# Eight-core attention and feed-forward kernel: the two small DMAs that carry each stage's row maxima move from SyncE's queue to ScalarE's

## The chip, the cores and the metric

The kernel runs on one Trainium2 chip with 8 cores. Each core works on one of the 8 batch entries and the cores exchange nothing. The time is device microseconds of the slowest core. Engines are named as the profile names them: PE (TensorE), DVE (VectorE), ACT (ScalarE), POOL (GpSimd), SP (SyncE). SPq is SP's queue of DMA issues.

## The reference, cut to what matters

Per core, x is 1024 tokens by 256 channels. There are 16 heads of 16 channels.

```
xn = layernorm(x) * gamma + beta
q, k, v = heads(xn @ Wq + bq), heads(xn @ Wk + bk), heads(xn @ Wv + bv)
q, k = rope(q), rope(k)
probs = softmax(causal(q @ k^T / 4))
x = layernorm(2 * x + (probs @ v) @ Wo + bo)
r = sigmoid(mix(x, mu_r) @ W_r); kk = square(relu(mix(x, mu_k) @ W_k))
out = layernorm(x + r * (kk @ W_v))
```

`mix` blends each token with the one before it. All 1024 x 1024 scores of a head are computed twice in this kernel: once to find each query's highest score, and once, with that maximum subtracted, to make the softmax weights.

## The kernel before, in words

**Set-up.** The input is normalised, turned, and multiplied by the weights of q and k. After the rotary step each of q and k is split into three bf16 parts (`high`, `middle`, `low`). The parts are written to DRAM (`q_parts`, `k_parts`) by `write_part` and read back by `load_stacks(u, g)` as stacks `q_stack`, `k_stack` of 96 rows, for half u of the tokens and group g of four heads. All of that goes over SP's queue. The stacks of half 1 (3 MB) are loaded from 63.7 us to between 80 and 85 us.

**Stages.** Attention has 12 stages, `STAGES[n] = (t0, t1, g)`: queries of tiles 0 to 3 for head groups 0 to 3 (stages 0 to 3), then tiles 4 and 5 (stages 4 to 7), then tiles 6 and 7 (stages 8 to 11). A stage goes through these steps:

- `max`: PE computes scores into one of three banks (L1047), DVE takes the maximum (L731 on the diagonal, L734 off it).
- `highest`, `split`, `mturn`, `mrow`: DVE splits the negated maxima into three bf16 parts, PE turns them into rows (L1057), DVE copies the rows to `mturn` in SBUF (L772).
- `mwrite` (L498): a DMA of 6 or 12 KB writes `mturn` to DRAM (`max_rows`). It waits for the copy of `mrow`.
- `mload` (L503): a DMA reads them back as three rows beside the queries in `q_stack`. It waits until the write has landed.
- `weights`: PE computes the scores again, now over 99 rows, so that the maximum is subtracted (L1075); ACT takes the exponential from one of three banks (L914). The first `weights` of stage n waits for `mload` n.
- `cut`: POOL zeroes what lies above the diagonal (L608). `pv`: PE multiplies by the values (L1097). `osum`: ACT takes out the sums (L923). `oturn`, `onorm`: PE turns them, DVE divides.

Here `max` m,i is item i of stage m and `weights` i is counted through all stages; stage 0 has `weights` 0 to 10, stage 1 has 11 to 21, stage 2 has 22 to 32. Beside the stages runs the feed-forward part in five pieces (`aturn`, `atT`, `oproj`, `y`, ... `ln2`, `out`).

**What sets the order.** `attention_order` walks once through a list of costs and ready times and returns `STEPS`. Every engine executes the steps that belong to it in the order of `STEPS`, and waits on semaphores. A step is put into the list once its chain is ready by the planner's costs. For `mwrite` and `mload` these are the engine's time and 2.3 us until the transfer counts as landed. An engine's instructions start in order, so a step that waits holds back all that stand behind it on that engine. The lines that ask for the maxima and those that build the chain are

```
if U == FIRST_UNIT[n]:
    pe.wait_ge(s_mload[n], 16)
...
chains.append([free["DVE"], [(("highest", n), "DVE", 0.1), (("split", n), "DVE", 0.5), (("mturn", n), "PE"),
                             (("mrow", n), "DVE", 0.2), (("mwrite", n), "SP", 0.3), (("mload", n), "SP", 0.3)]])
```

## Time and profile before

| what | value |
|---|---|
| time, median of 3 runs | 239.14 us (238.52 to 241.14) |
| profiled execution, span of its slowest core (core 1) | 238.1 us |
| spans of the eight cores | 230.1 to 238.1 us |
| busy share of the span, core 1 | PE 86%, DVE 73%, ACT 47%, POOL 29% |
| chain that ended last, by engine | PE 54%, DVE 25%, DMA 9%, issue 5%, ACT 2%, SPq 2% |
| DMA over the span | 16.58 MB, 68 GB/s to and from HBM |

The page gives no time of the profiled execution beside its span. The span runs from the first to the last instruction of core 1; the median of the runs is 1.0 us above it. The busy shares are means over stretches with different limits: DMA is heavy until after 80 us and nearly idle from 85 us, while ACT has little to do before 60 us.

### The profile page before, as it was taken

To read this page: it belongs to the slowest core of one execution; us is meant where nothing else is said; L and a number is where in the kernel's file an instruction comes from. 1 tells how busy PE (TensorE), PEld (TensorE's weight loads), DVE (VectorE), ACT (ScalarE), POOL (GpSimd) and SP (SyncE) were. 2 spreads that over 40 slices of the span, in tenths; PEclk is the share of its full clock that TensorE was granted. 3 is DMA by queue.
4 is the path that set the end of the run, shared out by engine and by line. 5 is a ranking of instruction groups with operands and counts; after the bars stand their busy time and mean duration, and the time that the engine had idled before them with its cause. 6 is when DMAs were issued, how large, how long until landed. Compare 5 with 4: busy or idle time off the path is not lost.

```text
span 238.1 us, 4422 instructions; the slowest of 8 cores (230.1 to 238.1 us)
## 1 busy us (share of the span) xinstructions
PE 204.2 (86%) x1454; PEld 113.4 (48%) x1454; DVE 173.7 (73%) x548; ACT 111.3 (47%) x218; POOL 70.1 (29%) x100
## 2 busy tenths in 40 slices
PE   7499881997798499799999999999999999979680
PEld 7454431662223155344454456445545666457660
DVE  0675998489968379998998888997887704544833
ACT  2030752153153266383675545666566587633120
POOL 2360629638024135623410202420120302302102
PEclk9857996599659689999999999999999999999677
DMA  5991568997299900000000000000000010100011
GB/s 151 291 199 37 188 211 169 194 216 260 90 176 180 180 8 5 3 5 2 1 5 3 3 0 6 0 3 2 0 5 0 5 45 0 48 0 3 0 44 44
DMA packets 17183, 16.58 MB, mean 70 GB/s; under 512 B 1816, under 2 KB 16649, under 8 KB 17161
## 3 DMA queue, kind: packets, MB, share of 16 engines
q1 hardware_dynamic: 17161, 16.30, 29.0%
q8 instruction: 12, 0.20, 0.4%
q14 instruction: 10, 0.08, 0.1%
HBM read 10.33 MB, written 5.87 MB: 68 GB/s over the span
## 4 chain that ended last, share of the span: by engine, by line
PE 54%; DVE 25%; DMA 9%; issue 5%; ACT 2%; SPq 2%; POOL 2%; POOLq 0%; DVEq 0%; ACTq 0%
PE bank L1097 12%; PE bank L1075 11%; PE bank L1047 10%; PE bank L986 10%; DVE junk L731 5%; DMA max_rows<-mturn 5%; DVE mx L734 4%; PE bank L1144 4%; PE bank L978 2%; DMA x_sb<-in_x 2%; DVE stats L639 2%; DVE mulc L663 1%; DVE rot_k L670 1%; DVE muls L663 1%; DMA q_stack<-max_rows 1%
## 5 line engine op out<-in xcount | busy, mean ns | idle before, releaser
L914 ACT ACTIVATE probs<-bank 128x512 f32<-128x512 f32 (+1 forms) x148 | 76.3, 592 | 43.6 <-PE bank L1075 43.0
L731 DVE CUSTOM_DVE_ANT_0 junk<-bank,causal 128x128 bf16<-128x128 f32 (+3 forms) x128 | 56.3, 485 | 14.6 <-PE bank L1047 14.2
L1047 PE MATMUL bank<-k_stack,q_stack 96*128 96x512 bf16 (+3 forms) x192 | 55.6, 353 | 2.8 <-DVE mx L731 1.6
L1075 PE MATMUL bank<-q_stack,k_stack 99*128 99x256 bf16 (+3 forms) x288 | 50.3, 284 | 4.3 <-DMA q_stack<-max_rows 3.2
L608 POOL TENSOR_SCALAR_AFFINE_SELECT probs<-probs 128x512 f32<-128x512 f32 x32 | 20.4, 645 | 90.4 <-ACT probs L914 90.4
L1097 PE MATMUL bank<-probs,v_padded 128*32 128x256 f32 (+2 forms) x640 | 45.7, 373 | 1.4 <-POOL probs L608 1.1
L734 DVE TENSOR_REDUCE mx<-bank 128x1 f32<-128x512 f32 x64 | 41.5, 683 | 5.6 <-PE bank L1047 5.6
L1075 PEld LDWEIGHTS bank<-q_stack,k_stack 99*128 99x128 bf16 x288 | 24.0, 99 | 26.4 <-issue 10.4
L1047 PEld LDWEIGHTS bank<-k_stack,q_stack 96*128 96x128 bf16 x192 | 17.9, 103 | 28.8 <-issue 14.7
L1097 PEld LDWEIGHTS bank<-probs,v_padded 128*32 128x32 f32 x640 | 14.3, 109 | 19.7 <-issue 16.7
L986 PE MATMUL bank<-w_v,xnT 128*128 128x256 f32 x32 | 10.7, 465 | 6.8 <-ACT v_padded L876 5.2
L531 POOL TENSOR_SCALAR vare<-mv 128x2 f32<-128x2 f32 (+2 forms) x12 | 2.3, 192 | 42.9 <-DVE mv L644 42.7
L923 ACT ACTIVATE osum<-bank 128x256 f32<-128x256 f32 (+1 forms) x12 | 5.5, 455 | 18.9 <-PE bank L1097 18.9
L834 DVE SCALAR_TENSOR_TENSOR z<-r_sb,bank 128x512 f32<-128x512 f32 (+1 forms) x5 | 2.9, 579 | 13.2 <-PE bank L986 13.2
L986 PEld LDWEIGHTS bank<-w_v,xnT 128*128 128x128 f32 x32 | 6.6, 229 | 10.6 <-issue 7.5
L1144 PE MATMUL bank<-xk,w_kk 128*128 128x256 f32 (+1 forms) x40 | 9.7, 406 | 2.1 <-DVE xk L823 2.1
L978 PE MATMUL bank<-xnT,w_k 128*128 128x512 f32 x16 | 9.6, 758 | 1.1 <-ACT xnT L858 1.1
L731 DVE DVE_READ_ACCUMULATOR2_ANT mx<- 128x1 f32 x128 | 10.5, 82 | 0.0
L1144 PEld LDWEIGHTS bank<-xk,w_kk 128*128 128x128 f32 x40 | 7.9, 245 | 3.0 <-DVE xk L823 2.5
L986 PE MATMUL bank<-w_r,xr 128*128 128x256 f32 x32 | 8.9, 428 | 0.0
L534 POOL TENSOR_TENSOR rdev<-vare,exponent 128x2 f32<-128x2 f32 (+2 forms) x12 | 8.5, 705 | 1.0
L864 ACT ACTIVATE parts_k<-rot_k 128x512 bf16<-128x512 f32 x4 | 2.5, 630 | 12.8 <-DVE rot_k L669 10.6
(93 smaller groups left out, 247.9 us busy)
## 6 DMA issues: line engine op xcount, KB each, us to landing
k_stack<-k_parts SPq DMA_DIRECT2D x8, 384.0 KB, 7.5
k_parts<-parts_k SPq DMA_DIRECT2D x4, 384.0 KB, 7.1
q_parts<-parts_q SPq DMA_DIRECT2D x6, 256.0 KB, 2.3
q_stack<-q_parts SPq DMA_DIRECT2D x8, 192.0 KB, 7.7
x_sb<-in_x SPq DMA_DIRECT2D x2, 512.0 KB, 6.6
k_parts<-parts_k SPq DMA_DIRECT2D x4, 256.0 KB, 4.8
q_stack<-q_parts SPq DMA_DIRECT2D x8, 128.0 KB, 8.1
out<-zo SPq DMA_DIRECT2D x3, 256.0 KB, 2.2
```

The costliest lines, as they stand in the source:

```text
L534: pool.tensor_tensor(rdev[:, n, 0:tiles], vare[:, n, 0:tiles], exponent[:, 0:tiles], ALU.pow)\
L608: pool.affine_select(out=tile, in_=tile, compare_op=ALU.is_ge, fill=0.0, base=0, pattern=[[0, HG], [1, P]], channel_multiplier=-1).then_in ...
L731: ins = dve.tensor_tensor_reduce(junk[:, slot, k * w:(k + 1) * w], scores, causal[:, CH - w:], 1.0, LOWEST, ALU.add, ALU.max, dst)
L734: ins = dve.tensor_reduce(dst, scores, AX.X, ALU.max)
L914: act.activation(probs[:, U % RING, heads[0]:heads[-1] + 1, 0:w], banks[S2_BANKS[i % N2]][:, 0:w * len(heads)] .rearrange("p (h t) -> p h ...
L923: act.activation(osum[:, n % 2, 0:w], banks[ACC][:, 0:w], ACT.Identity).then_inc(s_osum, 1)
L978: ins = pe.matmul(bank[:, :], w_sb[n][:, k, c * P:(c + 1) * P], xnT[:, u, k, :], start=(k == 0), stop=(k == KC - 1))
L986: ins = pe.matmul(bank[:, t * D:(t + 1) * D], src[:, k, t * P:(t + 1) * P], w_sb[w][:, k, :], start=(k == 0), stop=(k == KC - 1))
L1047: ins = pe.matmul(banks[S1_BANKS[slot]][:, k * w:(k + 1) * w], q_st[0:STACK, g * HG + h, t * P:(t + 1) * P], k_st[0:STACK, g * HG + h, hal ...
L1075: ins = pe.matmul(banks[S2_BANKS[i % N2]][:, k * w:(k + 1) * w], k_st[0:STACK + SHIFT, g * HG + h, j * P:(j + 1) * P], q_st[0:STACK + SHIF ...
L1097: ins = pe.matmul(banks[ACC][VW * h:VW * (h + 1), o + part * w:o + (part + 1) * w], v_pad[:, j, g * HG + h, :], probs[:, U % RING, h, part ...
L1144: ins = pe.matmul(bank[:, m * width(e):(m + 1) * width(e)], w_sb["kk"][:, k, m * P:(m + 1) * P], turned(xk, e)[:, k, :], start=(k == 0), s ...
```

## The change

`mwrite` and `mload` are issued from ACT's queue. Their waits and their operands stay as they are. In the planner they count as ACT steps of 0.4 us each (0.3 us on SP before), with the same 2.3 us until they count as landed. Since the planner now books them on ACT, and ACT is busy with exponentials in it, the order of the steps on all engines changes too.

```
-                chain[0] = free[engine] + (2.3 if engine == "SP" else 0.15)
+                chain[0] = free[engine] + (2.3 if engine == "SP" or step[0] in ("mwrite", "mload") else 0.15)
...
-                                             (("mrow", n), "DVE", 0.2), (("mwrite", n), "SP", 0.3), (("mload", n), "SP", 0.3)]])
+                                             (("mrow", n), "DVE", 0.2), (("mwrite", n), "ACT", 0.4), (("mload", n), "ACT", 0.4)]])
...
+                    elif kind == "mwrite":
+                        n = step[1]
+                        t0, t1, g = STAGES[n]
+                        number = SHIFT * HG * (t1 - t0)
+
+                        slot, use = S1_SLOT["mturn", n]
+                        act.wait_ge(s1_read[slot], use + 1)
+                        act.dma_start(m_dram[n, 0:number], mturn[0:number, n % 2, :]).then_inc(s_mwrite[n], 16)
+                    elif kind == "mload":
+                        n = step[1]
+                        t0, t1, g = STAGES[n]
+                        act.wait_ge(s_mwrite[n], 16)
+                        act.dma_start(q_st[STACK:STACK + SHIFT, g * HG:(g + 1) * HG, t0 * P:t1 * P],
+                                     m_dram[n, 0:SHIFT * HG * (t1 - t0)]
+                                     .rearrange("(s h t) n -> s h (t n)", s=SHIFT, h=HG)).then_inc(s_mload[n], 16)
```

The same two branches leave SP's loop. Lines between 499 and 914 shift by 15, so L914 of before (the exponential) is L899 of after, and the two DMAs are L909 and L914 there.

**SP, from the last parts of k to the stacks of half 1.** The rows are the DMAs in the order in which SP issues them.

```order
 L450 DMA k_parts<-parts_k 128x512 x2
-L498 DMA max_rows<-mturn 48x128
-L503 DMA q_stack<-max_rows 3x4x512
 L444 DMA q_parts<-parts_q 128x2x512 x2
 L457 DMA k_stack<-k_parts 96x4x512
```

The last two writes of q's parts no longer stand behind the maxima of stage 0. Further on, the `mwrite` of stage 1 stood behind the stack loads of groups 0 and 1, and its `mload` before those of group 3; after the change SP has nothing between the four groups.

**ACT, from the end of set-up through stage 0.** Before:

```order
L869 ACTIVATE parts_q<-rest_q 128x512 x2
L914 ACTIVATE probs<-bank 128x512 x4
L914 ACTIVATE probs<-bank 128x384 x4
L914 ACTIVATE probs<-bank 128x2x256 x2
L914 ACTIVATE probs<-bank 128x4x128
```

Now:

```order
L854 ACTIVATE parts_q<-rest_q 128x512 x2
L909 DMA max_rows<-mturn 48x128
L914 DMA q_stack<-max_rows 3x4x512
L899 ACTIVATE probs<-bank 128x512 x4
L899 ACTIVATE probs<-bank 128x384 x2
L909 DMA max_rows<-mturn 48x128
L899 ACTIVATE probs<-bank 128x384 x2
L899 ACTIVATE probs<-bank 128x2x256 x2
L914 DMA q_stack<-max_rows 3x4x512
L899 ACTIVATE probs<-bank 128x4x128
```

The `mwrite` of stage 1 stands behind the sixth exponential of stage 0 and its `mload` behind the tenth of eleven.

**PE, from the end of stage 0 to the first scores of stage 1.** Row L1057 is `mturn` of stage 2, the row L1075 128x512 x2 behind it begins with the first `weights` of stage 1. Before:

```order
L1047 MATMUL bank<-k_stack,q_stack 128x384 x2
L1097 MATMUL bank<-probs,v_padded 32x256 x4
L1047 MATMUL bank<-k_stack,q_stack 128x512
L1097 MATMUL bank<-probs,v_padded 32x128 x4
L1057 MATMUL bank<-ident,mparts 48x128
L1047 MATMUL bank<-k_stack,q_stack 128x512
L1075 MATMUL bank<-q_stack,k_stack 128x512 x2
```

Now:

```order
L1047 MATMUL bank<-k_stack,q_stack 128x384
L1097 MATMUL bank<-probs,v_padded 32x256 x4
L1047 MATMUL bank<-k_stack,q_stack 128x384
L1047 MATMUL bank<-k_stack,q_stack 128x512
L1097 MATMUL bank<-probs,v_padded 32x128 x4
L1057 MATMUL bank<-ident,mparts 48x128
L1075 MATMUL bank<-q_stack,k_stack 128x512 x2
```

The work ahead of stage 1's first scores is the same but for one `max` item, which now follows them.

## Rows read from the trace of the kernel before

**Rows 1.** The page, 40 equal slices of core 1's span (5.95 us each).

```profile
PEclk9857996599659689999999999999999999999677
DMA  5991568997299900000000000000000010100011
```

**Rows 2.** Waits, core 1: total us, times, longest.

```profile
ACT probs L914 <- PE bank L1075: 43.0, 37, 7.5
...
ACT osum L923 <- PE bank L1097: 18.9, 11, 4.0
...
PEld bank L1075 <- ACT probs L914: 7.0, 23, 0.5
...
PE bank L1075 <- DMA q_stack<-max_rows: 3.2, 1, 3.2
```

**Rows 3.** Chain that ended last, 67 to 81 us: start, us, what.

```profile
67.75 9.55 DMA max_rows<-mturn
77.31 3.31 DMA q_stack<-max_rows
```

**Rows 4.** Timeline of SP's queue, core 1: start, us, instruction.

```profile
60.59 0.97 SPq L444 DMA_DIRECT2D q_parts<-parts_q  x2
...
67.75 0.42 SPq L498 DMA_DIRECT2D max_rows<-mturn  x1
68.21 0.42 SPq L457 DMA_DIRECT2D k_stack<-k_parts  x1
...
77.31 0.71 SPq L503 DMA_DIRECT2D q_stack<-max_rows  x1
...
92.50 0.32 SPq L498 DMA_DIRECT2D max_rows<-mturn  x1
```

**Rows 5.** Stretches: length; busy PE, PEld, DVE, ACT, POOL; clock, DMA share, GB/s.

```profile
75.00:80.00 5.00, 1.81 (x19) 0.63 (x19) 2.99 (x11) 0.79 (x2) 3.37 (x4) 0.86 1.01 170
80.00:85.00 5.00, 4.33 (x13) 2.25 (x14) 2.00 (x5) 2.66 (x5) 0.63 (x1) 0.50 0.69 143
90.00:100.00 10.00, 9.72 (x101) 4.64 (x100) 9.90 (x25) 5.79 (x13) 6.42 (x8) 1.00 0.02 5
120.00:200.00 80.00, 78.92 (x694) 43.09 (x694) 61.79 (x185) 50.66 (x99) 12.63 (x20) 1.00 0.02 6
```

**Rows 6.** Core 5: PE's first `weights` of stage 1, and `mwrite` of stage 3.

```profile
77.59 0.61 PE L1075 MATMUL bank<-q_stack,k_stack 99*128 99x512 bf16 x2 [1.04 <-DMA q_stack<-max_rows]
...
88.52 0.32 SPq L498 DMA_DIRECT2D max_rows<-mturn  x1
```

**Rows 7.** Spans of three cores.

```profile
core 1: 238.1 us, clock 0.902
...
core 5: 234.7 us, clock 0.921
...
core 7: 236.1 us, clock 0.928
```

**Rows 8.** The two DMAs: ns min/median/max of issue, and write to landing.

```profile
L498 SPq DMA_DIRECT2D max_rows<-mturn x12: 295/298/420, 58.4 to 185.6; - x12
...
DMA to landing us min/median/max: 1.4/3.0/9.6
...
L503 SPq DMA_DIRECT2D q_stack<-max_rows x12: 707/708/728, 59.8 to 186.9; - x12
```

**Rows 9.** Timeline of ACT, core 1: exponentials of stages 0 and 1.

```profile
67.70 0.87 ACT L914 ACTIVATE probs<-bank 128x384 f32<-128x384 f32 x2 [0.26 <-PE bank L1075]
...
73.62 1.57 ACT L914 ACTIVATE probs<-bank 128x512 f32<-128x512 f32 x3 [3.93 <-PE bank L1075]
...
85.91 2.73 ACT L914 ACTIVATE probs<-bank 128x384 f32<-128x384 f32 x6 [1.23 <-PE bank L1075]
```

**Rows 10.** POOL's last part of q in half 1, and PE's first `weights` of stage 2.

```profile
56.66 2.27 POOL L551 TENSOR_TENSOR parts_q<-rest_q,parts_q 128x512 bf16<-128x512 f32 x2 [0.56 <-ACT parts_q L869]
...
90.99 0.39 PE L1075 MATMUL bank<-q_stack,k_stack 99*128 99x512 bf16 x1
```

More of the change, by code:

```diff
@@ L490, in _ @@
                         load_stacks(*step[1:])
-                    elif kind == "mwrite":
-                        n = step[1]
-                        t0, t1, g = STAGES[n]
-                        number = SHIFT * HG * (t1 - t0)
-                        slot, use = S1_SLOT["mturn", n]
-                        sp.wait_ge(s1_read[slot], use + 1)
-                        sp.dma_start(m_dram[n, 0:number], mturn[0:number, n % 2, :]).then_inc(s_mwrite[n], 16)
-                    elif kind == "mload":
-                        n = step[1]
-                        t0, t1, g = STAGES[n]
-                        sp.wait_ge(s_mwrite[n], 16)
-                        sp.dma_start(q_st[STACK:STACK + SHIFT, g * HG:(g + 1) * HG, t0 * P:t1 * P],
-                                     m_dram[n, 0:SHIFT * HG * (t1 - t0)]
-                                     .rearrange("(s h t) n -> s h (t n)", s=SHIFT, h=HG)).then_inc(s_mload[n], 16)
                     elif kind == "out":
```

## The prediction, made before the result was known

> **What bounds the kernel now.** I first read the clock and DMA slices of the page [rows 1] to find where the kernel is disturbed: after set-up the granted clock falls twice, to 6 and 5 tenths in slices 11 and 12 (60 to 71 us) and to 6 and 8 in slices 14 and 15 (77 to 89 us), and the DMA engines are 9 tenths busy in slices 12 to 14. From slice 15 on DMA is idle, and from 16 the clock is full until the tail. The stretches [rows 5] then say what limits which part. From 120 to 200 us PE is busy 78.92 of 80 us: there the sum of PE's work is the time. From 90 to 100 us DVE is busy 9.90 of 10 us: it takes the maxima and sets the pace. Between 75 and 85 us nobody works at full rate: PE 1.81 of 5 and then 4.33 of 5 at clock 0.50, DVE 2.99 and 2.00 of 5. This is the one hole in the attention part that a DMA makes, and the waits name it [rows 2]: PE waited 3.2 us, once, for `q_stack<-max_rows`, the `mload` of stage 1.
>
> The chain [rows 3] shows why. The `mwrite` of stage 1 was issued at 67.75 us and landed after 9.55 us; `mload` followed at 77.31 and took 3.31 us, so PE started at about 80.7. Twelve such writes took 1.4 us at best and 3.0 in the median [rows 8]. This one is a 12 KB transfer on the queue that had just been given the stack loads of groups 0 and 1, and loads went on behind it [rows 4]. All eight cores have this hole. On core 5 it is 1.04 us [rows 6]. The other end matters too: what a core loses here it does not win back, because DVE and then PE are full behind it. Core 1, with the long wait, ends at 238.1 us; core 5 at 234.7 [rows 7].
>
> **Part 1, `mwrite` of stage 1 leaves SP's queue.** Its place on ACT is behind the sixth exponential of stage 0. In the trace the sixth and seventh are the pair that starts at 67.70 us and ends at 68.57, so the sixth ends near 68.2 [rows 9]; the row copy of DVE is done before that, since SP issued the write at 67.75 without a wait for it [rows 4]. So it goes out at about 68.3, half a microsecond later than now. What it takes from there is not shown: the trace has no DMA on a second queue while SP's is full. The bounds are 1.4 us and 9.55 us [rows 3, 8]. I take 3.0, the median of the row, since all it moves is 48 rows of 256 bytes, and others of its kind, most of them on an empty queue, took that or less. The row that speaks for the short side is on core 1 itself: `mload`, also small, took only 3.31 us from 77.31 while the loads of group 2 were in flight [rows 3].
>
> The Trainium skill bears on this twice. The page "DMA: Bandwidth & Descriptors", section "Queues, rings and completion order", says that SP and ACT each own a ring on each DMA engine and that an engine goes round its rings packet by packet; by that the write passes the stack loads, as I take it. The same page, "Issuing engines are not separate DMA queues", says that DMAs from different engines run on the same 16 DMA engines and interleave, and that issuing on several saves only the sequencer's time; read strictly, the 9.55 us stay and the hole with them, which is the first rival below.
>
> `mload` of stage 1 stands behind the tenth exponential of stage 0. The eighth of them started at 73.62 [rows 9], behind a `pv` that now comes later in PE's order, so the tenth ends between 73.2 and 74.7. With 3.31 us to land [rows 3] the rows are there between 76.5 and 78.0. PE came to the first scores of stage 1 at 80.67 - 3.21 = 77.46 and now comes there one `max` item earlier or at the same time. The wait of 3.2 us goes but for 0 to 0.6 us. This decides at a latency of the write of about 5.5 us: later than that, ACT itself waits for it in front of `mload`.
>
> What is late next: behind the hole PE had clock 0.50 for 5 us, and from the first `weights` of stage 1 to the `mwrite` of stage 3 core 1 took 92.50 - 80.67 = 11.8 us, while core 5, with full clock behind its short wait, took 88.52 - 77.59 = 10.9 us [rows 3, 4, 6]. Without the hole the clock has no reason to fall at 80 us, so 0.9 us more comes back. It cannot be much more, since DVE needs its time there: it idled 5.0 of the 10 us from 75 to 85, and that is all there is to win before it is full from 90 us on [rows 5]. Gain of core 1: 3.2 + 0.9 = **4.1 us**, span 234.0. The other slow cores bound the metric: core 5 loses only 1.0 us here and would end at 233.7; core 7 starts from 236.1 [rows 7] and has a hole as long as core 1's. So the slowest core ends at about 234.0, and the 4.1 us count in full.
>
> **Part 2, SP is free.** The last two writes of q for half 1 were issued at 60.59 us behind `mload` of stage 0 [rows 4]; POOL had the last part ready at 58.93 [rows 10]. They and all stack loads start 1 to 2 us earlier, and group 3's loads no longer stand behind a blocked `mload`. No stage waits for a stack in the trace, so this is worth nothing, and costs nothing: the stacks are needed later than they land in either order.
>
> **Part 3, what ACT pays.** Each stage puts one write and one load on ACT. On SP their issue took 0.298 and 0.708 us [rows 8], 1.01 us per stage. Stage 0's pair stands before the first exponential, where ACT waited 7.5 us for PE [rows 2], and is free. The other 11 stages are 11.1 us of ACT's sequencer. ACT is busy 50.66 of 80 us in the PE-bound part [rows 5] and in all waits 43.0 us for scores and 18.9 us for `osum` [rows 2], so the room is there. What is not hidden is the case where PE needs a bank that ACT has not read yet. Bounds: 0 (every issue falls into ACT's waiting) and 11.1 us (every one on the path). PE's weight loads waited on the exponential 23 times out of 148, for 7.0 us in all [rows 2]: 11.1 x 23/148 = 1.7 us is an upper estimate if an issue falls at random, since a weight load that waits often still runs ahead of PE; ACT has 2% of the chain, which gives 0.2 us. I take **1.0 us**.
>
> Of the waits that come with the DMAs, those on `mrow` are met: in stage 3 the copy is done by 92.50 [rows 4], and ACT reaches the place behind the third exponential of stage 2, whose first scores start at 90.99 [rows 10], some 2 us later than that start. Those on the write are met as well, with four or more exponentials between the two. One `mload` is late: that of stage 2 stands behind the last exponential of stage 1, which ends at 88.6 [rows 9]. It lands 1.4 to 3.3 us later, at 90.0 to 91.9, and PE wants it at 90.99 [rows 10]: 0 to 0.9 us, I take **0.3**. In the later stages `mload` stands ahead of exponentials of the stage before it, and four or more groups of PE work lie between.
>
> **Part 4, the new order.** PE's, DVE's and ACT's work is the same in sum. Piece 1 of the feed-forward part moves towards the end: its `kproj` to `z` now stand among the last exponentials. DVE is busy only 61.79 of the 80 us up to 200 us [rows 5], so what it gets later it can take beside PE; I set this at 0, with -1 to +2 us as bounds.
>
> **Sum.** 239.14 - 4.1 + 1.0 + 0.3 = **236.3 us**, ratio 0.988. The profiled span of 238.1 would become 235.3; I leave the 1.0 us between span and median as it is.
>
> **Rivals.**
> First, the write is no faster: it shares the DMA engines with the stack loads and lands at 77.3 as before. PE's wait stays. ACT is held in front of `mload` from 74 to 77.3, with the last exponential of stage 0 behind it, which PE and `osum` wait for, but that ends within the wait for `mload`. Then 239.14 + 1.3 = 240.4 us. For it: both queues end on the same engines, busy at a share of 1.01 [rows 5]. Against it: the small `mload` of 3.31 us.
>
> Second, slower: the transfers of ACT's queue wait for all that SP has issued. SP now issues the four groups without a stop, so `mload`, issued at 77.3, stands behind group 3 too. DMA is busy for 0.69 of the 5 us from 80 [rows 5], so the last load ends near 83.4, and up to 2 us earlier with part 2; with its own time `mload` lands 1.5 to 4 us later than at 80.6. I take 3: 239.14 + 3.0 + 1.3 = 243.4 us. This needs a write that takes more than 5.5 us and a load that does not overtake, as it did in the trace.
>
> Third, the gain comes, and ACT gives it back: if half of the 11.1 us reach PE, since the stage's exponentials run in rows without a gap (six in 2.73 us [rows 9]) and each issue makes a hole in them, 239.14 - 4.1 + 5.5 + 0.3 = 240.8 us.
>
> Fourth, more comes back: no cost on ACT and none at stage 2, and the clock stays up over the whole stretch: 239.14 - 5.0 = 234.1 us.
>
> **How the numbers follow.** Forecast as summed: 0.45. More gain 0.10. Third rival 0.20, spread from 237.5 to 241.5. First rival 0.12, second 0.07. The remaining 0.06 is the new order doing harm or good beyond its bounds. A difference of 1% (2.4 us) is about what a measurement here can tell from none, so faster means below 236.7, slower above 241.5. Of the forecast, 0.38 lies below 236.7; with the fourth rival and 0.01 of the rest that is 0.49. Slower is the second rival, the end of the third and some of the rest: 0.14. Between: 0.37. The range from 233.5 to 241.5 leaves out the second rival and the ends.
>
> **What would show it.** In the trace after: the `mwrite` of stage 1, issued on ACT near 68 us, lands in 2 to 5 us while the stacks load; PE's wait for `q_stack<-max_rows` at 77 us is under 1 us and the clock between 80 and 85 us is 1.00; the `mwrite` of stage 3 comes about 4 us earlier on core 1; PE's busy time in the 80 us of the PE-bound part stays at 78 or more. The forecast is wrong if that write still takes 9 us, if PE's waits on L899 rise by more than 2 us, or if the hole moves to stage 2, where `mload` is late by more than 1 us.

## The result, and the profile after

The changed kernel is slower. It took 247.39 and 246.09 us, against a median of 240.77 us of the kernel before measured beside it (238.52 to 241.14): a ratio of **1.0262, 95% interval 1.0172 to 1.0353**. (Runs in which the cores of a die were slower at a lower granted clock, three of the changed kernel's five, are left out, here and in all medians below.) Forecast were 236.3 us and a range of 233.5 to 241.5. The profiled execution took 247.39 us; its slowest core is core 3, with a span of 245.6 us. That core is shown, where nothing else is said.

The clock and DMA slices, which answer to [rows 1], are 6.14 us each:

```profile
PEclk9959996795559597999999999999799999999778
DMA  5991759996999000000000000000000010010001
```

The clock is low in slices 10 to 12, 14 and 16, between 55 and 98 us. That is the part in which it fell before too, but it is low for longer: from 55 to 100 us the granted clock was 0.70 on this core and 0.70 to 0.81 on the eight, before 0.77 to 0.85. It is also low in one slice of a part that was full before: slice 29, at 172 to 178 us. The stretches say the same; the first three and the fourth answer to [rows 5], and the columns are the same (length; busy PE, PEld, DVE, ACT, POOL; clock, DMA share, GB/s):

```profile
75.00:80.00 5.00, 1.79 (x20) 0.56 (x19) 2.65 (x13) 0.95 (x2) 1.61 (x2) 0.99 0.82 132
80.00:85.00 5.00, 4.68 (x14) 2.22 (x15) 2.61 (x8) 3.31 (x7) 1.92 (x3) 0.50 0.03 6
90.00:100.00 10.00, 8.56 (x75) 4.67 (x67) 8.97 (x22) 5.83 (x12) 3.37 (x5) 0.83 0.01 3
120.00:200.00 80.00, 76.25 (x686) 39.34 (x689) 62.85 (x191) 49.34 (x97) 12.74 (x21) 0.98 0.02 6
160.00:180.00 20.00, 17.61 (x144) 7.86 (x137) 14.14 (x42) 10.27 (x20) 2.51 (x4) 0.91 0.01 3
```

For the last row the kernel before had, on core 1:

```profile
160.00:180.00 20.00, 19.86 (x160) 10.38 (x159) 16.94 (x48) 12.10 (x23) 2.31 (x3) 1.00 0.01 2
```

PE is busy 1.79 us between 75 and 80 us, where it was 1.81: the hole is still there. From 90 to 100 us PE and DVE both lost a microsecond. And in the part where PE's work is the time, PE is busy 76.25 of 80 us instead of 78.92; 2.25 us of that are in the last row, a hole that the kernel before does not have. All eight cores have it (PE busy 17.6 us of the 20).

The chain that ended last has the two DMAs of [rows 3] again, the last two lines here, and ahead of them the write and the load of stage 0 (start, us, what):

```profile
56.64 3.05 DMA max_rows<-mturn
59.71 4.02 DMA q_stack<-max_rows
...
67.55 9.39 DMA max_rows<-mturn
76.96 3.31 DMA q_stack<-max_rows
```

Before, stage 0's write was in the chain of core 1 with less than half of that time, and its load was not in it:

```profile
58.37 1.43 DMA max_rows<-mturn
```

The write of stage 1, alone on ScalarE's queue, took 9.39 us, after 9.55 on SP's. Its time did not come from its own queue. In the 6.7 us from 67.6 us on, the DMA engines worked on one queue only (packets, MB, share of 16 engines; over 100% counts packets that overlap):

```profile
q1 hardware_dynamic: 1269, 1.19, 108.8%
```

```profile
q1 hardware_dynamic: 323, 0.31, 107.0%
q10 hardware_dynamic: 64, 0.01, 7.9%
```

So not one packet of the write ran in those 6.7 us, and then 64 of them ran within 1.7 us. SP's queue, which answers to [rows 4], shows what had been issued ahead of it (start, us, instruction):

```profile
55.40 2.20 SPq L444 DMA_DIRECT2D q_parts<-parts_q  x2
60.17 0.33 SPq L457 DMA_DIRECT2D k_stack<-k_parts  x1
...
67.45 2.21 SPq L461 DMA_DIRECT2D q_stack<-q_parts  x3
```

The transfers of `q_parts` were issued behind stage 0's load before, at 60.59 us on core 1 and 59.17 on core 3; now they go out at 55.40, ahead of stage 0's write at 56.64, and the stack loads follow from 60.17. Stage 0's write took 3.05 us among them and its load 4.02 (e13 and e15 below test this). On core 0 PE waited 3.87 us for that load:

```profile
66.47 0.61 PE L1075 MATMUL bank<-q_stack,k_stack 99*128 99x512 bf16 x1 [3.87 <-DMA q_stack<-max_rows]
```

ScalarE itself, answering to [rows 9]:

```profile
67.55 0.32 ACTq L909 DMA_DIRECT2D max_rows<-mturn  x1
...
76.96 0.72 ACTq L914 DMA_DIRECT2D q_stack<-max_rows  x1
77.72 0.60 ACT L899 ACTIVATE probs<-bank 128x512 f32<-128x512 f32 x1 [3.65 <-DMA max_rows<-mturn]
```

It stood 3.65 us in front of `mload`, and with it the last exponential of stage 0, which PE's `pv` was waiting for. Of PE's rows the first two are the front's hole and the third is the late one:

```profile
79.17 0.43 PE L1097 MATMUL bank<-probs,v_padded 128*32 128x128 f32 x8 [2.97 <-POOL probs L593]
...
80.32 1.04 PE L1075 MATMUL bank<-q_stack,k_stack 99*128 99x512 bf16 x2 [0.56 <-DMA q_stack<-max_rows]
...
175.03 0.41 PE L1110 MATMUL bank<-ident,osum 128*128 128x128 f32 x2 [1.66 <-ACT ka L944]
```

In a row of the waits the hole would read as POOL's. It is the write's: POOL waited for the exponential, and that for the DMA. The issue of the DMAs on ScalarE and the time to landing, answering to [rows 8]:

```profile
L909 ACTq DMA_DIRECT2D max_rows<-mturn x12: 302/302/365, 56.6 to 187.6; - x12
...
DMA to landing us min/median/max: 1.4/2.2/9.4
...
L914 ACTq DMA_DIRECT2D q_stack<-max_rows x12: 712/712/1177, 59.7 to 189.8; - x12
```

### The profile page after: what moved, and what is told of

It reads as the page before. It is cut to its first block, busy times and chain, and to the rows that moved or that the text cites. A ratio compares the mean times of both kernels' runs of the same rounds, so it can differ in the third digit from the quotient of the medians.

```text
span 245.6 us, 4422 instructions; the slowest of 8 cores (241.0 to 245.6 us)
## 1 busy us (share of the span) xinstructions
PE 207.0 (84%) x1454; PEld 112.9 (46%) x1454; DVE 175.3 (71%) x548; ACT 111.9 (46%) x218; POOL 70.0 (28%) x100
## 4 chain that ended last, share of the span: by engine, by line
PE 51%; DVE 22%; DMA 12%; issue 7%; ACT 3%; POOL 2%; SPq 1%; POOLq 0%; ACTq 0%; DVEq 0%
PE bank L1075 13%; PE bank L1097 11%; PE bank L1047 11%; PE bank L986 10%; DMA max_rows<-mturn 5%; DMA x_sb<-in_x 4%; DVE junk L716 4%; PE bank L1144 3%; DMA q_stack<-max_rows 3%; DVE mx L719 2%; DVE mulc L648 2%; DVE muls L648 2%; ACT probs L899 2%; DVE stats L624 2%; PE bank L1110 1%
## 5 line engine op out<-in xcount | busy, mean ns | idle before, releaser
L899 ACT ACTIVATE probs<-bank 128x512 f32<-128x512 f32 (+1 forms) x148 | 77.7, 591 | 60.6 <-PE bank L1075 56.7
L1047 PE MATMUL bank<-k_stack,q_stack 96*128 96x512 bf16 (+3 forms) x192 | 59.0, 372 | 1.8 <-DVE mx L716 0.9
L1075 PE MATMUL bank<-q_stack,k_stack 99*128 99x256 bf16 (+3 forms) x288 | 52.7, 295 | 2.5 <-DMA q_stack<-max_rows 1.8
L1097 PE MATMUL bank<-probs,v_padded 128*32 128x256 f32 (+2 forms) x640 | 46.2, 378 | 3.9 <-POOL probs L593 3.1
L1075 PEld LDWEIGHTS bank<-q_stack,k_stack 99*128 99x128 bf16 x288 | 25.1, 102 | 24.4 <-issue 11.4
L1047 PEld LDWEIGHTS bank<-k_stack,q_stack 96*128 96x128 bf16 x192 | 18.5, 106 | 29.8 <-issue 16.3
L1144 PE MATMUL bank<-xk,w_kk 128*128 128x256 f32 (+1 forms) x40 | 9.1, 378 | 3.3 <-DVE xk L808 2.7
L986 PE MATMUL bank<-w_r,xr 128*128 128x256 f32 x32 | 9.5, 448 | 0.0
L1144 PEld LDWEIGHTS bank<-xk,w_kk 128*128 128x128 f32 x40 | 7.1, 217 | 4.7 <-DVE xk L808 3.4
L624 DVE BATCH_NORM_STATS2 stats<-x_sb 128x6 f32<-128x256 f32 x8 | 2.8, 414 | 7.7 <-DMA x_sb<-in_x 7.7
```

The lines of the kernel that those rows point to most:

```text
L899: act.activation(probs[:, U % RING, heads[0]:heads[-1] + 1, 0:w], banks[S2_BANKS[i % N2]][:, 0:w * len(heads)] .rearrange("p (h t) -> p h ...
L986: ins = pe.matmul(bank[:, t * D:(t + 1) * D], src[:, k, t * P:(t + 1) * P], w_sb[w][:, k, :], start=(k == 0), stop=(k == KC - 1))
L1047: ins = pe.matmul(banks[S1_BANKS[slot]][:, k * w:(k + 1) * w], q_st[0:STACK, g * HG + h, t * P:(t + 1) * P], k_st[0:STACK, g * HG + h, hal ...
L1075: ins = pe.matmul(banks[S2_BANKS[i % N2]][:, k * w:(k + 1) * w], k_st[0:STACK + SHIFT, g * HG + h, j * P:(j + 1) * P], q_st[0:STACK + SHIF ...
L1097: ins = pe.matmul(banks[ACC][VW * h:VW * (h + 1), o + part * w:o + (part + 1) * w], v_pad[:, j, g * HG + h, :], probs[:, U % RING, h, part ...
L1144: ins = pe.matmul(bank[:, m * width(e):(m + 1) * width(e)], w_sb["kk"][:, k, m * P:(m + 1) * P], turned(xk, e)[:, k, :], start=(k == 0), s ...
```

## The experiments

Each ratio is to the kernel before, measured beside it on the same chip, with its 95% interval.

| run | order of steps | maxima DMAs on | second half's stacks | ratio |
|---|---|---|---|---|
| e1 | changed | SP | as they stand | 1.0281 (1.0204 to 1.0359) |
| e2 | before | ScalarE | as they stand | 1.0075 (1.0045 to 1.0105) |
| e3 | before | SP | all behind stage 1's load | 1.0061 (1.0026 to 1.0095) |
| e4 | changed | ScalarE | all behind stage 1's load | 1.0407 (1.0357 to 1.0456) |
| e5 | before | SP | spread | 0.9803 (0.9766 to 0.9840) |
| e6 | changed, relu 0 moved | SP | as they stand | 1.0133 (1.0086 to 1.0179) |
| e7 | changed, turn 3 moved | SP | as they stand | 1.0226 (1.0175 to 1.0276) |
| e8 | changed, feed-forward places of before | SP | as they stand | 1.0695 (1.0651 to 1.0738) |
| e9 | before | ScalarE | spread | 1.0125 (1.0084 to 1.0167) |
| e10 | planned with no charge to ScalarE | ScalarE | as they stand | 1.0203 (1.0160 to 1.0245) |
| e11 | changed | ScalarE | spread | 1.0353 (1.0293 to 1.0413) |
| e12 | changed, both moved | ScalarE | spread | 1.0122 (1.0077 to 1.0167) |
| e13 | before, four loads at once | ScalarE | spread, q_parts held | 1.0053 (1.0012 to 1.0095) |
| e14 | changed, both moved | SP | spread | 0.9792 (0.9745 to 0.9840) |
| e15 | before, four loads at once | ScalarE | spread | 1.0167 (1.0108 to 1.0227) |

### The change in its two halves: e1 and e2

e1 keeps the changed lines of the planner and issues from SP as before; e2 keeps the planner of before and issues from ScalarE:

```diff
 e1, against before
-chain[0] = free[engine] + (2.3 if engine == "SP" else 0.15)
+chain[0] = free[engine] + (2.3 if engine == "SP" or step[0] in ("mwrite", "mload") else 0.15)
-(("mwrite", n), "SP", 0.3), (("mload", n), "SP", 0.3)]])
+(("mwrite", n), "ACT", 0.4), (("mload", n), "ACT", 0.4)]])
 e2, against before
-    sp.dma_start(m_dram[n, 0:number], mturn[0:number, n % 2, :])...
+    act.dma_start(m_dram[n, 0:number], mturn[0:number, n % 2, :])...     (and the load likewise)
```

> The planner's lines of the change alone: the new order of all steps, but both DMAs still issued by SP. Order theory: most of the loss is the order, since pieces of the feed-forward part now stand among the last exponentials and PE's idle time from 160 to 180 us goes with them; then this kernel takes 244 to 246 us against 240.8 before. Queue theory: the loss comes from ACT's queue (its wait for the write in front of the tenth exponential, and the load of stage 0 that collides with SP's transfers); then this kernel stays within 1% of before, 239 to 242 us, and SP's write of stage 1 again takes about 9.5 us.

> The engine alone: the order of before on PE, DVE and POOL, both DMAs issued by ACT at the places they have in that order. Queue theory: 243 to 246 us, with ACT waiting 3 to 4 us for the write of stage 1 and PE behind it. Order theory: within 1% of before, 239 to 242 us. The write of stage 1 should again start to move only when the stack loads issued before it are through, 6 to 7 us after its issue, although its packets are on another queue; a queue served in turn would give 3 us or less.

Measured: 245.53 us for e1 (median of only three runs) and 242.13 for e2, against 240.09. For e1 these medians alone would give 1.0226, inside the interval of the 1.0281 in the table. The order of steps alone makes the whole loss. The move of the two DMAs alone costs 0.75%, and the two prices do not add up in the changed kernel. In e2 the write of stage 1 again took 8.1 to 9.6 us, by core, and ScalarE stood 2.5 to 3.5 us in front of its load. PE has the same row as in the changed kernel, here of e2's core 2, where stage 0's load comes late:

```profile
65.96 1.03 PE L1075 MATMUL bank<-q_stack,k_stack 99*128 99x512 bf16 x2 [3.60 <-DMA q_stack<-max_rows]
```

e1 has the hole at 160 to 180 us too, on all eight cores; core 7, in the columns of the stretches:

```profile
160.00:180.00 20.00, 17.61 (x139) 8.02 (x138) 14.43 (x41) 9.95 (x19) 1.27 (x2) 0.91 0.01 2
```

e2 does not have it: PE is busy 19.83 to 19.87 us there on its eight cores. So the hole belongs to the order.

### What makes the write late: e3, e4 and e5

e3 puts the 16 stack loads of the second half (groups 0 to 3) behind stage 1's load on SP's queue; e4 does so in the changed kernel, by a wait of SP:

```diff
 e3, against before
-for step in STEPS:
+late = [s for s in STEPS if s[0] == "stack"]
+rest = [s for s in STEPS if s[0] != "stack"]
+at = rest.index(("mload", 1)) + 1
+for step in rest[:at] + late + rest[at:]:
 e4, against after
 elif kind == "stack":
+    sp.wait_ge(s_mload[1], 16)
     load_stacks(*step[1:])
```

> The kernel before, with one change in SP's order: the stack loads of half 1 stand behind the write and the load of stage 1's maxima instead of around them. All other engines keep their order. Backlog theory (a small DMA waits for the descriptors of all DMAs issued before it): the write of stage 1 takes 1.4 to 2 us instead of 9.5, PE's wait of 3.2 us at 77 us is gone, and the time is 236 to 237.5 us, which is what the prediction had wanted from the change. Rival: the stacks arrive 4.6 us later and PE waits for them at the first scores of stages 4 to 7, so that the time is 240 us or more.

> The kernel after, where SP waits for the load of stage 1's maxima before it issues the stack loads of half 1. Backlog theory: the write of stage 1 from ACT takes 1.4 to 2 us, ACT's wait of 3.6 us in front of the tenth exponential and PE's 3.9 us wait for the load of stage 0 shrink or go, and the time falls by 4 to 6 us, to 241 to 243. What is left over the 236 to 237.5 of the kernel before with the same edit is the price of ACT's issues and the order, 4 to 6 us. If instead the write were slow because it is issued by ACT, the time stays at 246 to 247.

Measured: 241.76 us for e3 and 249.81 for e4; neither gained, and both missed the time of the backlog theory. e3's time is in its rival's range, but not by the rival's path. SP's queue of e3's core 2 shows why:

```profile
65.00 0.34 SPq L501 DMA_DIRECT2D max_rows<-mturn  x1
66.39 0.71 SPq L506 DMA_DIRECT2D q_stack<-max_rows  x1
...
77.36 0.42 SPq L501 DMA_DIRECT2D max_rows<-mturn  x1
86.06 0.70 SPq L506 DMA_DIRECT2D q_stack<-max_rows  x1
```

Stage 1's write is now short, 1.39 us from its issue to the load's. Stage 2's, with the stacks ahead of it, took 8.70. The hole had moved one stage, and PE paid there:

```profile
88.36 0.61 PE L1078 MATMUL bank<-q_stack,k_stack 99*128 99x512 bf16 x1 [4.67 <-DMA q_stack<-max_rows]
```

e4 has that hole too (PE waits 1.2 to 5.4 us for stage 2's load), and ScalarE's place adds to it: `mload` 1 stands behind exponentials, so SP's stacks came only from 71.56 us on (core 2), and PE waited 2.88 us there for one, up to 4.51 on other cores. e5 therefore spreads the loads so that none is just ahead of a write:

```diff
 e5, against before
-for step in STEPS:
+queue = [s for s in STEPS if s[0] != "stack"]
+for g, behind in ((1, 1), (0, 1), (2, 2), (3, 3)):
+    queue.insert(queue.index(("mload", behind)) + 1, ("stack", 1, g))
+for step in queue:
```

> The kernel before with its own order of steps and every DMA on SP; only the place of the stack loads of the second half of the heads on SP's queue changes: the transfers of the first two stacks of each go behind the load of stage 1's maxima, those of the third behind the load of stage 2's, those of the fourth behind the load of stage 3's. Theory backlog (what costs the maxima's two DMAs their time is the bytes issued just ahead of them, whichever queue they are on; with all stacks behind stage 1's load the 9.4 us only moved to stage 2): no write of maxima takes over 3 us now, TensorE's hole ahead of the twelfth and thirteenth stage's maxima is gone at both places, and the time is 235.5 to 238.5, a ratio of 0.98 to 0.99. Rival A (the stacks are needed early, and arrive too late this way): TensorE waits over 2 us for a q_stack at the first pass of the fourth group, and the time is that of before or above, 240 to 243. Rival B (the front's time is slack that the later stages give back to ScalarE's work): both holes are gone and the time is still 239.5 to 241.

Measured: **234.93 us against 238.85, 0.9803**, the theory's ratio (the time is 0.6 us below its range). SP's queue on core 5, and then the twelve writes' time to landing there:

```profile
65.40 0.33 SPq L501 DMA_DIRECT2D max_rows<-mturn  x1
66.82 0.71 SPq L506 DMA_DIRECT2D q_stack<-max_rows  x1
67.58 0.45 SPq L457 DMA_DIRECT2D k_stack<-k_parts  x1
...
76.53 0.31 SPq L501 DMA_DIRECT2D max_rows<-mturn  x1
78.59 0.71 SPq L506 DMA_DIRECT2D q_stack<-max_rows  x1
```

```profile
DMA to landing us min/median/max: 1.4/1.4/2.0
```

And the stretches of that core, which answer to [rows 5]:

```profile
75.00:80.00 5.00, 4.96 (x39) 2.23 (x32) 4.78 (x17) 3.73 (x8) 3.03 (x4) 1.00 0.40 69
80.00:85.00 5.00, 4.78 (x64) 2.19 (x62) 4.93 (x16) 2.52 (x6) 3.88 (x5) 1.00 0.82 159
```

PE goes from 1.81 to 4.96 busy us, the clock is full, and DVE has hardly any idle time left. The sums of stage 1 are read out at 83.3 us instead of 87.2 (median over the cores), and the last stage's at 203.5 instead of 206.7: 3.2 us of 3.9 reach the end.

### What in the order costs: e6, e7, e8 and e10

Against e1, e6 moves one step in the list and e7 two, the turn of stage 3's maxima and the copy behind it; e8 takes the attention steps from the new order and puts each step of the projection and feed-forward part behind as many `max`, `weights` and `pv` steps as before. e10 is the changed kernel with the planner's charge to ScalarE taken out:

```diff
+STEPS = moved(STEPS, ("relu", 0), ("xr", 0))                                  # e6
+STEPS = moved(moved(STEPS, ("mturn", 3), ("weights", 22)), ("mrow", 3), ("mturn", 3))   # e7
-(("mwrite", n), "ACT", 0.4), (("mload", n), "ACT", 0.4)
+(("mwrite", n), "ACT", 0.0), (("mload", n), "ACT", 0.0)                        # e10
```

> The changed order with its DMAs on SP (as in e1_order_only), with one step moved: the first ScalarE step of the feature map of the first half tile of the feed-forward part (relu 0) stands right behind the TensorE step whose result it reads instead of behind four more exponential steps. Theory one step (the hole of 2 to 3 us at 160 to 180 us, in which the clock also falls to about half, hangs on this one step): TensorE is busy over 19 us of the 20 from 160 on, and the time is 2 to 3.5 us under e1_order_only: 243.5 to 245.5. Rival (the whole feed-forward part stands too late and the hole only opens elsewhere, or costs nothing since ScalarE is what the end waits for): within 1 us of e1_order_only, 246.5 to 248.5.

> The changed order with its DMAs on SP (as in e1_order_only), with TensorE's turn of stage 3's maxima and its two followers put back behind the exponential step behind which they stood before. Theory waits add up: TensorE's wait of 1.3 to 1.45 us for VectorE's maxima at that turn is gone and 1.0 to 1.5 us of the loss of 7 us goes with it, 246.0 +- 0.5. Rival (that wait is a symptom: VectorE's maxima come at the pace of VectorE and the wait moves to the next matmul that needs them): 247 to 248, with the same wait in another row.

> The changed order for the attention steps alone, DMAs on SP; the 100 or so steps of the output projection and the feed-forward part stand where they stood before, counted in steps of maxima, exponentials and value passes. Theory feed (half of the loss arises behind 140 us, from the places of the projection and feed-forward steps): the sums of the eighth to the twelfth stage come no later against e1_order_only's own front than before, and the time is 4 us under e1_order_only, 242.5 to 244.5. Rival front (the loss is made by the attention steps of stages 2 to 5, and what stands behind them only carries it on): 246.5 to 249.

> The change as it is, but for the planner's charge to ScalarE for each maxima DMA: 0.0 us instead of 0.4. The steps then stand nearly as before (61 of the 647 places of the other steps differ, against 482 in the change). Theory charge (the change loses through the order that this charge makes, not through the queue): 241 to 243.5, a ratio of 1.003 to 1.013 like e2_act_only. Rival (any new order from this planner costs some per cent, since the old one was settled on by trials): 245 or more.

**e6** came 1.5% below e1's ratio (1.0133 against 1.0281, three runs each), with intervals that do not meet. In the changed kernel ScalarE's rows are

```profile
172.33 2.06 ACT L899 ACTIVATE probs<-bank 128x512 f32<-128x512 f32 x4 [3.28 <-PE bank L1075]
174.25 0.63 ACT L944 ACTIVATE ka<-bank 128x512 f32<-128x512 f32 x1
```

The relu of piece 0 stood behind four exponentials whose scores came late, and PE could not go on into the bank it reads: the 1.66 us seen above, and then a granted clock of 0.50 from 176 to 178 us. This wait of 1.7 us is there on all eight cores of the changed kernel, e1, e4, e7 and e11, and on none of e6, e12 and e14, in which relu 0 is moved. In e6 the same instruction follows its matmul at once, and the stretch is nearly whole again (core 3):

```profile
168.56 0.60 ACT L954 ACTIVATE ka<-bank 128x512 f32<-128x512 f32 x1 [2.46 <-PE bank L1154]
```

```profile
160.00:180.00 20.00, 19.27 (x168) 9.53 (x160) 16.85 (x50) 11.80 (x24) 1.27 (x2) 1.00 0.01 2
```

**e7** settles nothing: 1.0226 lies 0.5% below e1 but within its interval, and PE's wait that it was to remove is still 1.02 to 1.13 us, after 1.3 to 1.45 in e1; the kernel before has such a wait as well. **e8** missed both expectations and is the slowest of all. Its places, counted by attention steps, make PE wait for DVE where it did not before, 2.45 us at 172.88 us on core 1. It says that a mixture of two orders is a third order, and nothing on where the new one loses. **e10** fell between its expectations: 1.0203. Its interval overlaps that of the changed kernel (1.0172 to 1.0353), so no gain from taking the charge out is shown; it does not meet that of e2 (1.0045 to 1.0105), though only 61 of the 647 places of the other steps differ from before, against 482 in the change. All 61 lie between the first `weights` of stage 0 and the last `cut` of stage 1, where e10 puts `weights` ahead of `max` items of stages 2 to 4. It has no hole at 160 to 180 us (PE busy 19.83 to 19.87 on its eight cores). Its loss is in the front: the sums of stage 2 are read out at 101.7 us, after 99.3 in e2 (medians over the cores), and those of the last stage at 211.9 after 209.9. So a few places in the front cost 1.3% by themselves.

### Do the two causes add up, and what does ScalarE cost: e9, e11 to e15

All of these have the stack loads spread. With the DMAs on ScalarE, SP does not know when a load has been issued, so it waits for its landing. e9 has the order of before, e11 the changed one, e12 the changed one with e6's and e7's moves; e14 is e12 with the DMAs issued from SP, its queue ordered as in e5:

```diff
 e9, against e2, and e11, against after
 elif kind == "stack":
+    sp.wait_ge(s_mload[max(1, step[2])], 16)
     load_stacks(*step[1:])
```

> The order of the kernel before; the two maxima DMAs of each stage issued by ScalarE as in the change; and the stack loads spread as in e5_stacks_spread, each now waiting on SP for the maxima load that it is to stand behind. Theory backlog (the queue is not what counts, the bytes issued just ahead are): the write of stage 1's maxima lands 1.4 to 3 us after its issue on ScalarE's queue too, ScalarE pays under 1 us, and the time is 235 to 237.5, a ratio of 0.98 to 0.99. Rival (the maxima DMAs on ScalarE cost 0.75% by ScalarE's issue time, backlog or not, as e2_act_only against before would have it): 236.5 to 237.5 and no less, with stage 1's write short; the two are told apart by whether this is over e5_stacks_spread's ratio of 0.980 by 0.0075 or by under 0.004.

> The change as it is, its new order and ScalarE's DMAs, with SP's stack loads spread as in e5_stacks_spread. Theory additive (backlog and order are two separate prices): 2% under the changed kernel, 241.5 to 244, a ratio of 1.010 to 1.020. Rival (in the new order the stacks and turns are set otherwise and later holes swallow it, as they did where all stacks stood behind stage 1's load): 246 or more.

> As e11_changed_spread, with the two moves of steps that brought 1.5% and 0.5% each by itself: relu 0 right behind the step that it reads, and the turn of stage 3's maxima where it stood before. Theory additive: a ratio of 0.99 to 1.00 to the kernel before, 237 to 240; the changed order is then paid back in full except for what ScalarE pays. Rival (the gains overlap, because relu 0's hole is there only when the front is late): 241 to 244.

> The changed order with all DMAs on SP, with relu 0 and the turn of stage 3's maxima moved as in e6 and e7 and the stacks spread as in e5. Theory additive (1.028 less 1.5%, less 0.5%, less 2%): 0.984 to 0.992. The changed order then costs 0.5 to 1% more than the old one (0.980) beyond the two steps found. Rival (the spread brings nothing in the changed order, as e11_changed_spread has it with ScalarE's DMAs): 1.003 to 1.012.

Measured: e9 242.28 us (1.0125), e11 247.40 (1.0353), e12 242.69 (1.0122), e14 234.23 (0.9792). The spread that gave 2.0% from SP gave nothing from ScalarE. With both moves the changed order is as fast as the old one, whichever engine issues: e12 equals e9 and e14 equals e5 within the intervals, and e12 lies 2.3% below e11. Two pairs differ in the issuing engine and what hangs on it: e9 and e5 by 3.2%, e12 and e14 by 3.3%. The theories of e9, e11 and e12 failed on this, and e14 came out below its theory's range. e9's core 0 shows the mechanism. ScalarE's rows first:

```profile
67.38 0.31 ACTq L910 DMA_DIRECT2D max_rows<-mturn  x1
...
72.48 0.60 ACT L900 ACTIVATE probs<-bank 128x512 f32<-128x512 f32 x1 [3.45 <-PE bank L1076]
72.71 0.72 ACTq L915 DMA_DIRECT2D q_stack<-max_rows  x1
```

The write landed in 1.3 us, at 68.7. The load was issued 4.0 us later, because it stands behind an exponential that waited 3.45 us for PE. From SP, in e5, it followed its write after 1.39 us on the same core. SP's stacks waited for its landing, and PE for them:

```profile
75.16 0.33 SPq L457 DMA_DIRECT2D k_stack<-k_parts  x1
```

```profile
81.89 0.61 PE L1048 MATMUL bank<-k_stack,q_stack 96*128 96x512 bf16 x1 [4.18 <-DMA q_stack<-q_parts]
```

PE has this wait on all eight cores, 3.98 to 5.28 us.

Could the places be mended by hand? e15 puts the loads of stages 0 to 3 right behind their writes on ScalarE, and e13 also keeps SP from sending the last `q_parts` transfers ahead of stage 0's maxima:

```diff
 e15, against e9
+for early in range(4):
+    STEPS = moved(STEPS, ("mload", early), ("mwrite", early))
 e13, against e15
 if kind == "write":
+    if step[1:] in (("q", 1, 1), ("q", 1, 2)):
+        sp.wait_ge(s_mload[0], 16)
     write_part(*step[1:])
```

> As e9_spread_act (the order of before, maxima DMAs on ScalarE, stacks spread), with what SP's order gave for nothing put back by hand: the loads of the maxima of stages 0 to 3 stand right behind their writes on ScalarE, not behind exponential steps, and SP holds the last two transfers of q_parts until the load of stage 0's maxima is in. Theory place (ScalarE costs because a DMA in its queue stands behind exponentials that wait for TensorE, and because SP, freed, issues bulk ahead of the maxima): 3 us or more of e9_spread_act's loss against e5_stacks_spread of some 7.5 us come back, a ratio of 0.985 to 0.998. Rival price (ScalarE pays in its own time for 24 issues and for two or three waits on a write): 1.005 to 1.015 as before.

> As e13_act_as_sp without SP's hold on the q_parts transfers: these collide again with stage 0's maxima (write 3 to 4.5 us instead of 1.4). Theory place: between e9_spread_act and e13_act_as_sp, 0.5 to 1% above the latter. Rival (stage 0 has slack, its maxima are not what the exponentials wait for): the same as e13_act_as_sp within 0.3%.

Measured: e13 240.60 us (1.0053), e15 242.73 (1.0167). The hold on `q_parts` is worth 1.1%, so stage 0 has no slack; its write took 1.4 to 3.2 us with the hold, by core, and 2.5 to 5.6 without. Without it, loads at once gain nothing on e9 (e15 was expected below e9 and is not). And e13 is in the rival's range, not in the theory's: PE's waits for the stacks are gone (0.7 us at most), but ScalarE waits for the write instead. e13's core 0:

```profile
74.22 0.31 ACTq L923 DMA_DIRECT2D max_rows<-mturn  x1
...
78.47 0.73 ACTq L928 DMA_DIRECT2D q_stack<-max_rows  x1
79.30 2.62 ACT L913 ACTIVATE probs<-bank 128x512 f32<-128x512 f32 x6 [4.21 <-DMA max_rows<-mturn]
...
79.95 1.37 PE L1089 MATMUL bank<-q_stack,k_stack 99*128 99x384 bf16 x3 [3.05 <-ACT probs L913]
```

Six exponentials stood 4.21 us behind one write, stage 2's (3.42 to 5.41 us on the other cores), and PE then 3.05 us behind ScalarE. The write was that slow because of a backlog again: SP, which waits here for stage 1's load to land, had issued the stacks of groups 1 and 0 from 67.99 to 73.8 us, right ahead of it. In e5 they went out from 66.61 to 70.7 us on this core, and the write at 75.47 took 1.62 us. Where the write was short, ScalarE stood in front of the load for 1.60 us only (stage 1). So e13's loss is in part the backlog and not ScalarE; how much, no run tells. One with all DMAs on SP and the same waits for landing would. On a queue that also computes, the load either stands behind exponentials and is late, or ahead of them and makes them late. SP has nothing else to do while it waits.

## Why the prediction was wrong, step by step

**Part 4, the new order, set at 0 with -1 to +2 us as bounds, is the step that failed by most.** The order alone costs 2.8%, with an interval of 2.0 to 3.6%, 5 to 9 us (e1). I argued from sums, that DVE has room up to 200 us, so that what it gets later lies beside PE. The loss is not in a sum but in dependences. About half of it is one: relu 0 behind four exponentials (e6: 1.5%, some 3.6 us). The rest, 1.3%, is in the front: in e6 the sums of stage 3 are read out at 110.3 us, 2.6 us later than before, and those of the last stage 1.7 us later (medians over the cores). There the changed order, with its relu and turn moved, is no worse than the old one once the stacks are spread: e14 and e5 are the same, 0.9792 and 0.9803. From e6 to e14 that is 3.4% for the spread and the turn together, while the spread gave 2.0% in the old order. So what the changed order loses in the front goes when the backlog and the turn's place go; how much is due to each, the runs do not tell. The place of relu 0 could have been read from the order beforehand.

**Part 1: the write of stage 1 was to take 3.0 us off SP's queue; it took 9.39.** The bound taken for the far end was the true value. The row I leaned on, `mload` with 3.31 us among loads of group 2, did not speak for overtaking: by then most of what had been issued ahead of it was through. The gain of 4.1 us never arose, and the first rival's mechanism is what happened: the write no faster, ScalarE held in front of `mload` (3.65 us). Its price of 240.4 us missed the order and also the last exponential, which I had said would end within the wait; PE's `pv` waited 2.97 us for it. A sign named for a wrong forecast is thus there, a write of 9 us, and two named for a right one are missing: the clock between 80 and 85 us is 0.50 and not 1.00, and PE is busy 76.25 and not 78 us of the 80 in the PE-bound part. Of the two sections of "DMA: Bandwidth & Descriptors" in the Trainium skill, "Issuing engines are not separate DMA queues" fits: moved to the other engine's queue, the write took 9.39 us after 9.55. What I took from "Queues, rings and completion order", that the small write passes the stack loads, the trace contradicts with 1269 packets of one queue and none of the other.

That the backlog is the cause, and the queue is not, is shown by both engines with it and without it. From SP, stage 1's write takes 9.55 us with the stacks ahead of it and 1.39 without (e5, core 0); from ScalarE it takes 9.39 with them and 1.3 without (e9, core 0). In e5 all twelve writes are short, 1.4 to 3.1 us on its eight cores, and 2.0% is gained. The estimate of 4.1 us for a front without the hole was good: e5's stage 1 came 3.9 us earlier, and 3.9 us are what its median gained (238.85 to 234.93).

**Part 2, that a free SP is worth and costs nothing, failed.** It sends `q_parts` not 1 to 2 but 3.8 us earlier on the core shown (55.40 after 59.17), into stage 0's write (3.05 us) and load (4.02). PE waited 1.19 us for it on core 3 and 3.87 on core 0. Holding these transfers back is worth 1.1% between e15 and e13.

**Part 3, ScalarE pays 1.0 us:** its own issue time, 0.302 and 0.712 us per stage, is as small as assumed, and e2's 0.75%, 1.8 us, holds it and part 2 and the wait in front of `mload` together. The price is not the issue time but the waiting around it: a load late behind exponentials, or exponentials late behind a write. With the stacks spread, issuing from ScalarE costs 3.2 to 3.3% (e5 to e9, e14 to e12), but that holds also SP's waits for landing, which make the stacks late (e9) or put them right ahead of the next write (e13). No run takes the two apart, so the price of ScalarE's place alone is not known. `mload` of stage 2 was late by nothing that matters in the changed kernel, since PE itself came to it 2.0 us later than in the kernel before (93.01 against 90.99).

**The chances:** slower by over 1% had 0.14, most of it on other paths than the one taken: the order doing harm beyond its bounds was part of a remainder of 0.06. The second rival, transfers of ScalarE's queue waiting for all that SP has issued, had the rule that the trace bears out, and put it at `mload` instead of at the write. Its 243.4 us lie nearest to the result, but the 2.8% of the order are not in them.

The best versions are e5 and e14, which cannot be told apart, and both beat the kernel before by 2%. Neither issues from ScalarE.

## What to carry to other kernels

A small DMA that others wait for was not saved by the other engine's queue here; what counted is how many bytes had been issued just ahead of it on either, so move the bulk behind it, a piece per stage, and check that the next small one is free too. Before a dependent DMA goes onto an engine that computes, name the instruction it will stand behind and the ones that will stand behind its wait. Where a planner's costs change, read each moved step that another engine needs before it can go on: sums of busy time do not show one step behind four.

## What the runs showed of the hardware

The write on ScalarE's queue had no packet for 6.7 us while SP's queue ran 1269, and after that 64 within 1.7 us. Its 9.39 us against 1.3 to 1.4 us with nothing ahead (stage 1 in e9 and e13) is about the time of what had been issued before it, as if both queues were served in order of issue. Stage 2's write in e13 fits: issued at 74.22 us, 0.4 us behind the last of SP's stack loads, it had 37 of its 64 packets moved by 76.5 us, beside 514 of SP's queue, and landed after 4.2 us. That the order of issue is the rule is my reading; only SP's and ScalarE's queues were tried.
